# Sparse attention: the product by the inverse row sums on POOL, with the later work of a tile one step later

## The chip, the cores and the metric

The kernel runs on one core of a Trainium2 chip. The metric is the device time of one execution in microseconds (us), as the median of several runs. The core has five engines with queues of their own: TensorE (PE in the profile; its weight loads are listed apart as PEld), VectorE (DVE), ScalarE (ACT), GpSimd (POOL) and SyncE (SP), which here only issues DMAs. They meet by semaphores alone.

## The reference

The network has four layers on an input of 4 images of 56 x 56 pixels with 128 channels, all in float32: windowed attention, channel attention, sparse attention with an expert-choice layer, and self-attention with a recurrence. The change lies in sparse attention:

```python
spike_bool = _spike_indicators(x, Ws, bs)
mask = _sparse_mask(S, spike_bool)       # local window, every 64th key, first 4 keys
Q = x @ Wq + bq
K = x @ Wk + bk
V = x @ Wv + bv
scores = jnp.einsum('bid,bjd->bij', Q, K) * scale
scores = jnp.where(mask[None, :, :], scores, -jnp.inf)
w = jax.nn.softmax(scores, axis=-1)
w = jnp.nan_to_num(w, nan=0.0)
out = jnp.einsum('bij,bjd->bid', w, V)
return out @ Wo + bo
```

A token sees the 128 tokens before it and itself, every 64th token of its image and the first four, if they fired. Its weights are the exponentials of its scores divided by their sum. The change concerns that division.

## The kernel before

The stages run one after the other, with a barrier of all engines between them. The residual stays in SBUF, channels on the partitions. The sparse stage first makes Q, K and V times Wo, then the spikes and the mask; its last block is the loop that the change touches. It is written out in full, with no loop on the chip: 100 tiles (`MTILES`), 25 for each image, each of 128 queries (`ROWS`) and 308 keys (`COLS`): 256 local ones (`LOCAL`) and 52 that every query sees.

What happens to tile n, engine by engine:

- POOL, L1469: adds the band of the local window to the mask, 128 x 256, into one of three slots of `masked_band`. It may do so once the band of tile n-3 is used up.
- PE, `scores` (L1500, L1501): queries by the 256 local and the 52 other keys into one of two PSUM banks of `score_ps`.
- DVE, `add_band` (L1582): adds scores and masked band into one of four slots of `probs`, with the maximum of each row; then L1586, the negative maximum, one element per partition.
- ACT, `exponential` (L1544): the exponential in place, with the row sums.
- DVE, `normalise`: the sum is kept above 1e-30 (L1568), inverted (L1571), and L1573 multiplies the 308 columns of `probs` by the inverse, in place.
- PE, `turn` (L1508): three transposes of `probs` into `turned_ps`; ACT, `copy_turned` (L1551), copies them to SBUF.
- PE, `product` (L1518, L1521): two pieces of V and the values of the other keys by the turned weights, summed in PSUM.
- DVE, `add` (L1594): adds the result and the bias to the residual.

A float32 matmul has two passes here, each with a weight load of its own; a transpose has one.

The order on each engine is the order of the code: every engine has a loop over steps s, in which it does its parts for several tiles. A part cannot start before the one ahead of it in its queue. In step s PE does the scores of tile s, the turn of tile s-2 and the product of tile s-3; ACT copies tile s-2 and then does the exponential of tile s; DVE normalises tile s-1, does `add_band` of tile s and then adds tile s-3. SP loads the pieces of V into a ring of six slots, each as soon as the last tile that uses the slot's old piece has its product.

Of the kernel before, what the change touches and what calls it, by code (L numbers as in the profile page):

```python
# [15 lines left out]
ALU = mybir.AluOpType  # L16
# [993 lines left out]
def sparse_attention(nc, ctx, resid, io, ident, mean_w, eps):  # L1010
# [6 lines left out]
    ROWS = C  # L1017
    PER_IMAGE = -(-N // ROWS)
    MTILES = B * PER_IMAGE
    LOCAL = WINDOW + ROWS  # L1020
# [3 lines left out]
    COLS = LOCAL + GLOBALS  # L1024
# [153 lines left out]
    with ExitStack() as own:  # L1178
# [17 lines left out]
        start = sb1("start", [TILES, 1])  # L1196
# [195 lines left out]
    band = sb("band", [ROWS, LOCAL])  # L1392
# [3 lines left out]
    mask = sb("mask_wide", [ROWS, PADDED])  # L1396
    masked_band = sb("masked_band", [ROWS, 3, COLS])
    probs = sb("probs", [ROWS, 4, KEYS])
# [4 lines left out]
    row_inv = sb("row_inv", [ROWS, 4])  # L1403
# [54 lines left out]
    @block.gpsimd  # L1458
    def _(pool):
        nc.gpsimd.memset(ones_row[:, :], 1.0).then_inc(constants, 1)  # L1460
        nc.gpsimd.memset(probs[:, :, :], 0.0).then_inc(constants, 1)
        nc.gpsimd.memset(every_values[:, :, :], 0.0).then_inc(constants, 1)
        pool.wait_ge(band_in, 16)
        pool.wait_ge(mask_out_act, len(ACT_SPANS))
        pool.wait_ge(mask_out_dve, len(DVE_SPANS) + 4)
        for n in range(MTILES):
            at_least(pool, biased, n - 2)
            start = start_of(n)
            nc.gpsimd.tensor_tensor(masked_band[:, n % 3, 0:LOCAL], band[:, :], mask[:, start:start + LOCAL], ALU.add)                .then_inc(band_done, 1)  # L1469

    @block.sync
    def _(sp):
# [17 lines left out]
    @block.tensor  # L1490
    def _(pe):
        def scores(n):
            u, b, start, window = n % 2, n // PER_IMAGE, start_of(n), window_of(n)
            at_least(pe, biased, n - 1)
            if n == 0:
                pe.wait_ge(mask_out_act, len(ACT_SPANS))
                pe.wait_ge(mask_out_dve, len(DVE_SPANS) + 4)
            query = q_t[:, b * N + start:b * N + start + ROWS]
            s = score_ps[:, u, :]
            nc.tensor.matmul(s[:, 0:LOCAL], query, k_t[:, window:window + LOCAL], start=True, stop=True)  # L1500
            nc.tensor.matmul(s[:, LOCAL:COLS], query, k_every[:, b, :], start=True, stop=True)                .then_inc(scores_done, 1)  # L1501

        def turn(n):
            u = n % 2
            pe.wait_ge(probs_done, n + 1)
            at_least(pe, turned_out, n - 1)
            for x in range(3):
                mm = nc.tensor.transpose(turned_ps[:, u, x * ROWS:(x + 1) * ROWS],  # L1508
                                         probs[:, n % 4, x * C:(x + 1) * C], ident[:, :])
            mm.then_inc(turned, 1)  # L1510

        def product(n):
            u, b = n % 2, n // PER_IMAGE
            pe.wait_ge(turned_out, n + 1)
            at_least(pe, added, n - 1)
            for x, piece in enumerate(pieces_of(n)):
                pe.wait_ge(values_in[piece % RING], 16 * (piece // RING) + 16)
                nc.tensor.matmul(out_ps[:, u, 0:ROWS], values[:, piece % RING, :], weights_t[:, u, x, :],  # L1518
                                 start=(x == 0), stop=False)
            pe.wait_ge(every_in[b % 2], 32 * (b // 2) + 32)  # L1520
            nc.tensor.matmul(out_ps[:, u, 0:ROWS], every_values[:, b % 2, :], weights_t[:, u, 2, :],  # L1521
                             start=False, stop=True).then_inc(out_done, 1)

        pe.wait_ge(constants, 3)
        for k, (a, z) in enumerate(SPANS[:6]):
            nc.tensor.matmul(mask_bank(k)[:, 0:z - a], ones_row[:, :], local_mask[0:1, a:z], start=True, stop=True)                .then_inc(mask_done, 1)
        pe.wait_ge(mask_out_dve, len(DVE_SPANS))
        a, z = LAST_SPAN
        nc.tensor.matmul(out_ps[:, 1, 0:z - a], ones_row[:, :], local_mask[0:1, a:z], start=True, stop=True)
        nc.tensor.matmul(out_ps[:, 1, z - a:z - a + GLOBALS], ones_row[:, :], every_mask[:, :], start=True, stop=True)            .then_inc(mask_done, 1)  # L1530
        for s in range(MTILES + 3):
            if s < MTILES:
                scores(s)
            if 0 <= s - 2 < MTILES:
                turn(s - 2)
            if 0 <= s - 3 < MTILES:
                product(s - 3)

    @block.scalar
    def _(act):  # L1540
        def exponential(n):
            u = n % 4
            act.wait_ge(neg_done, n + 1)
            nc.scalar.activation(probs[:, u, 0:COLS], probs[:, u, 0:COLS], ACT.Exp, bias=neg_max[:, u:u + 1],  # L1544
                                 scale=SCALE, accum_out=row_sum[:, u:u + 1]).then_inc(exp_done, 1)

        def copy_turned(n):
            u = n % 2
            act.wait_ge(turned, n + 1)
            at_least(act, out_done, n - 1)  # L1550
            nc.scalar.activation(weights_t[:, u, :, :].rearrange("p x n -> p (x n)"), turned_ps[:, u, 0:3 * ROWS],  # L1551
                                 ACT.Copy).then_inc(turned_out, 1)

        for k, (a, z) in enumerate(ACT_SPANS):
            act.wait_ge(mask_done, k + 1)
            nc.scalar.activation(mask[:, a:z], mask_bank(k)[:, 0:z - a], ACT.Copy).then_inc(mask_out_act, 1)
        for s in range(MTILES + 2):
            if 0 <= s - 2 < MTILES:
                copy_turned(s - 2)
            if s < MTILES:  # L1560
                exponential(s)

    @block.vector
    def _(dve):
        def normalise(n):
            u = n % 4
            dve.wait_ge(exp_done, n + 1)
            nc.vector.tensor_scalar(row_inv[:, u:u + 1], row_sum[:, u:u + 1], 1e-30, None, ALU.max)\  # L1568
                .then_inc(sum_safe, 1)
            dve.wait_ge(sum_safe, n + 1)  # L1570
            nc.vector.reciprocal(row_inv[:, u:u + 1], row_inv[:, u:u + 1]).then_inc(inv_done, 1)  # L1571
            dve.wait_ge(inv_done, n + 1)
            nc.vector.tensor_scalar(probs[:, u, 0:COLS], probs[:, u, 0:COLS], row_inv[:, u:u + 1], None,  # L1573
                                    ALU.mult).then_inc(probs_done, 1)

        def add_band(n):
            u = n % 4
            dve.wait_ge(scores_done, n + 1)
            at_least(dve, turned, n - 3)
            dve.wait_ge(band_done, n + 1)  # L1580
            nc.vector.memset(gate[:, :], 0.0)
            nc.vector.tensor_tensor_reduce(probs[:, u, 0:COLS], score_ps[:, n % 2, 0:COLS], masked_band[:, n % 3, :],  # L1582
                                           1.0, -3e38, ALU.add, ALU.max, row_max[:, u:u + 1]).then_inc(biased, 1)
            dve.wait_ge(biased, n + 1)

            nc.vector.tensor_scalar(neg_max[:, u:u + 1], row_max[:, u:u + 1], NEG / 10, -SCALE, ALU.max, ALU.mult)\  # L1586
                .then_inc(neg_done, 1)

        def add(n):
            dve.wait_ge(out_done, n + 1)  # L1590
            skip = n % PER_IMAGE * ROWS - start_of(n)
            start = n // PER_IMAGE * N + start_of(n)
            at = resid[:, start + skip:start + ROWS]
            nc.vector.scalar_tensor_tensor(at, out_ps[:, n % 2, skip:ROWS], bo[:, 0:1], at, ALU.add, ALU.add)\  # L1594
                .then_inc(added, 1)

        dve.wait_ge(constants, 3)
        dve.wait_ge(loaded, 5 * 16)
        for k, (a, z) in enumerate(DVE_SPANS):
            dve.wait_ge(mask_done, k + 4)  # L1600
            nc.vector.tensor_copy(mask[:, a:z], mask_bank(k + 3)[:, 0:z - a]).then_inc(mask_out_dve, 1)
        dve.wait_ge(mask_done, 7)
        a, z = LAST_SPAN
        nc.vector.tensor_copy(mask[:, a:z], out_ps[:, 1, 0:z - a]).then_inc(mask_out_dve, 1)
        for u in (0, 1, 2):
            nc.vector.tensor_copy(masked_band[:, u, LOCAL:COLS], out_ps[:, 1, z - a:z - a + GLOBALS])\
                .then_inc(mask_out_dve, 1)
        for s in range(MTILES + 3):
            if 0 <= s - 1 < MTILES:
                normalise(s - 1)  # L1610
            if s < MTILES:
                add_band(s)
            if 0 <= s - 3 < MTILES:
                add(s - 3)


def expert_choice(nc, ctx, resid, io, ident, mean_w, eps):
# [1230 lines left out]
```

## Time and profile before

| | |
|---|---|
| runs | 3153.03, 3139.04, 3151.21 us; median 3151.21 |
| the profiled execution | 3148.86 us |
| its span, first to last instruction | 3147.0 us |
| mean granted TensorE clock | 0.959 |
| busy share of the span: PE, PEld, DVE, ACT, POOL | 90%, 65%, 72%, 56%, 25% |
| the loop of sparse attention | about 1463 to 1675 us of the span |

The busy shares are averages over very different stages; the loop is some 7% of the span and has to be read by itself. Matmuls overlap each other, so a busy PE is not a PE at its peak, and for PE the starts of its weight loads tell more than its busy time. In the rows "idle before" is the time for which an engine stood still ahead of an instruction, and behind the arrow stands what ended it.

### The profile page before, as it was taken

Reading aid. Unit: us, or ns where it says so; the run is one execution under the profiler, and the core shown is the slowest. Engines: PE = TensorE matmul, PEld = TensorE weight load, DVE = VectorE, ACT = ScalarE, POOL = GpSimd, SP = SyncE. Lnnn points to the kernel's source line nnn. Section 1 sums busy time; section 2 is a strip of 40 time slices with the busy share of each in tenths; the row PEclk is TensorE's granted clock in tenths of the full one; section 3 lists DMA queues with packets and bytes.
Section 4 is the critical chain, followed back from the end, with each engine's and each line's share of the span. In section 5 each row is a group of like instructions: output and inputs, shape, how many; then the busy total and the mean of one; then the engine's idle time right before and its main releaser. Section 6 shows DMA issues by size and latency. Waiting matters only on the chain. (4 is left out here: it accounts for less than half of the span.)

```text
span 3147.0 us, 60845 instructions
## 1 busy us (share of the span) xinstructions
PE 2840.3 (90%) x15930; PEld 2039.1 (65%) x15930; DVE 2270.8 (72%) x7001; ACT 1763.0 (56%) x4108; POOL 784.0 (25%) x882
## 2 busy tenths in 40 slices
PE   6799998699999999998888777789999999999897
PEld 4477775355555555455775554379888888888646
DVE  4599995588787878366775523778888888888653
ACT  2499993355555555355446521755555555555474
POOL 5388882022333232211330100300020010200100
PEclk9899999799999999999999898999999999999898
DMA  8622224401010100030110172521222222212102
GB/s 238 198 67 67 67 67 124 128 17 31 16 33 18 33 12 18 8 84 18 37 36 9 55 277 103 144 68 55 69 68 59 72 60 58 78 51 62 39 0 82
DMA packets 270062, 214.31 MB, mean 68 GB/s; under 512 B 54126, under 2 KB 246917, under 8 KB 268034
## 3 DMA queue, kind: packets, MB, share of 16 engines
q1 hardware_dynamic: 265378, 195.05, 20.9%
q0 software_dynamic: 4560, 17.79, 2.1%
q8 instruction: 55, 0.90, 0.1%
q14 instruction: 69, 0.57, 0.1%
HBM read 130.06 MB, written 67.33 MB: 63 GB/s over the span
## 5 line engine op out<-in xcount | busy, mean ns | idle before, releaser
L2413 ACT ACTIVATE self_whole<-self_score_ps,self_shift 128x448 f32<-128x448 f32 (+1 forms) x700 | 445.2, 636 | 390.3 <-PE self_score_ps L2335 352.5
L927 PE MATMUL chan_out_ps<-chan_probs,chan_scaled 128*128 128x448 f32 (+1 forms) x1400 | 644.6, 544 | 10.8 <-ACT chan_part L991 9.6
L2354 PE MATMUL self_out_ps<-self_probs,self_key 128*128 128x448 f32 (+1 forms) x2100 | 550.3, 371 | 14.5 <-DVE self_probs L2456 14.1
L2335 PE MATMUL self_score_ps<-self_zt,self_key_t 128*128 128x448 f32 (+1 forms) x2100 | 550.9, 371 | 11.6 <-DMA self_key_t<-self_zt 11.6
L948 DVE TENSOR_SCALAR_CACHE_REDUCE chan_probs<-chan_score_ps 128x448 f32<-128x448 f32 (+1 forms) x700 | 426.9, 621 | 152.8 <-PE chan_score_ps L916 137.4
L916 PE MATMUL chan_score_ps<-chan_g_row,chan_f_cols 96*128 96x448 f32 (+1 forms) x700 | 493.2, 712 | 20.5 <-DMA chan_values<-hh_scratch 17.1
L2456 DVE TENSOR_TENSOR self_probs<-self_whole,self_probs 128x448 fp32r<-128x448 f32 (+1 forms) x700 | 456.6, 652 | 23.9
L2354 PEld LDWEIGHTS self_out_ps<-self_probs,self_key 128*128 128x128 f32 (+1 forms) x2100 | 393.3, 189 | 64.1 <-DVE self_probs L2456 18.4
L2335 PEld LDWEIGHTS self_score_ps<-self_zt,self_key_t 128*128 128x128 f32 x2100 | 394.3, 190 | 57.7 <-issue 21.9
L985 ACT ACTIVATE chan_probs<-chan_probs,chan_neg_max 128x3136 f32<-128x3136 f32 (+1 forms) x100 | 291.0, 2910 | 206.6 <-DVE chan_neg_max L955 206.6
L2454 DVE CAST self_probs<-self_whole 128x448 fp32r<-128x448 f32 (+1 forms) x700 | 294.8, 421 | 116.0 <-ACT self_whole L2413 100.8
L927 PEld LDWEIGHTS chan_out_ps<-chan_probs,chan_scaled 128*128 128x128 f32 (+1 forms) x1400 | 263.7, 191 | 170.2 <-issue 139.9
L1007 POOL TENSOR_TENSOR resid<-resid,chan_part 128x448 f32<-128x448 f32 x196 | 221.1, 1135 | 519.1 <-ACT chan_part L991 519.0
L569 POOL TENSOR_TENSOR window_probs<-window_probs,window_row_inv 112x560 f32<-112x560 f32 x224 | 247.6, 1122 | 68.3 <-DVE window_row_inv L655 68.3
L916 PEld LDWEIGHTS chan_score_ps<-chan_g_row,chan_f_cols 96*128 96x128 f32 (+1 forms) x700 | 134.0, 192 | 165.8 <-issue 111.8
L683 ACT ACTIVATE window_probs<-window_probs,window_neg_max 112x280 f32<-112x280 f32 x448 | 231.0, 521 | 13.8 <-DVE window_neg_max L649 13.7
L642 DVE CUSTOM_DVE_ANT_0 window_probs<-window_score_ps,window_bias 112x280 f32<-112x280 f32 x448 | 184.1, 445 | 6.1 <-issue 4.3
L596 PE MATMUL window_turned_ps<-ident,window_probs 112*100 112x112 f32 x1344 | 173.7, 266 | 4.4 <-POOL window_probs L569 2.1
L991 ACT ACTIVATE chan_part<-chan_out_ps 128x448 f32<-128x448 f32 x196 | 103.2, 532 | 130.6 <-PE chan_out_ps L927 128.9
L2269 POOL DMA_DIRECT2D self_inverse_row<-self_inverse_t x3 | 1.7, 551 | 624.4 <-ACT self_inverse_t L2425 624.4
L596 PEld LDWEIGHTS window_turned_ps<-ident,window_probs 112*100 112x100 f32 x1344 | 132.6, 130 | 30.4 <-issue 19.6
L2413 ACT ACTIVATION_READ_ACCUMULATOR self_whole<-self_score_ps,self_shift 128x1 f32 (+1 forms) x700 | 134.6, 192 | 0.0
(326 smaller groups left out, 4353.2 us busy)
## 6 DMA issues: line engine op xcount, KB each, us to landing
expert_mlp_w<-in_weight SPq DMA_DIRECT2D x32, 1024.0 KB, 9.6
self_key_t<-self_zt SPq DMA_DIRECT2D x192, 128.0 KB, 2.2
self_key<-self_z SPq DMA_DIRECT2D x192, 128.0 KB
window_values<-window_strip SPq DMA_DIRECT2D x112, 150.0 KB
self_z<-self_in_z SPq DMA_DIRECT2D x28, 448.0 KB
window_strip<-window_v POOLq DMA_DIRECT2D x16, 630.0 KB, 7.3
sparse_values<-sparse_v SPq DMA_DIRECT2D x108, 64.0 KB, 1.8
resid<-in_x SPq DMA_DIRECT2D x4, 1568.0 KB, 15.3
```

The lines of the kernel that those rows point to most:

```text
L569: nc.gpsimd.tensor_tensor(part, part, inverse, ALU.mult).then_inc(probs_done, 1)
L596: mm = nc.tensor.transpose(turned_ps[:, h % 2, x * TILE:(x + 1) * TILE], probs[:, u, h, x * LOT:(x + 1) * LOT], ident[0:TILE, 0:TILE])
L683: e = nc.scalar.activation(probs[:, u, h, 0:KEYS], probs[:, u, h, 0:KEYS], ACT.Exp, bias=neg_max[:, u, h:h + 1], accum_out=row_sum[:, u, h ...
L916: nc.tensor.matmul(score_ps[0:rows_of(t), k % SBANKS, 0:CHUNK], f_cols[:, u, at:at + rows_of(t)], g_row[:, image_of(t) % 2, c * CHUNK:(c + ...
L927: mm = nc.tensor.matmul(out_ps[:, n % 2, 0:CHUNK], scaled[0:rows_of(t), u, m, :], probs[0:rows_of(t), u, m, c * CHUNK:(c + 1) * CHUNK], st ...
L948: nc.vector.tensor_scalar(probs[rows, u, m, c * CHUNK:(c + 1) * CHUNK], score_ps[rows, k % SBANKS, 0:CHUNK], -1.0, None, ALU.mult, ALU.min ...
L985: nc.scalar.activation(probs[rows, u, m, :], probs[rows, u, m, :], ACT.Exp, bias=neg_max[rows, u, m:m + 1], scale=-1.0, accum_out=row_sum[ ...
L2335: mm = nc.tensor.matmul(score_ps[:, c, 0:CHUNK], key_t[:, u, k, :], zt[:, q, bass.ds(b * N + (c0 + c) * CHUNK, CHUNK)], start=(x == 0), st ...
L2354: mm = nc.tensor.matmul(out_ps[:, c, 0:CHUNK], key[0:rows, u, k, :], probs[0:rows, u, q, c, :], start=(first and x == 0), stop=(last and x ...
L2413: nc.scalar.activation(whole[0:rows, c, :], score_ps[0:rows, c, 0:CHUNK], ACT.Exp, bias=shift[0:rows, 0:1], accum_out=sums[0:rows, u, c:c ...
L2454: nc.vector.tensor_copy(probs[0:rows, u, 0, c, :], whole[0:rows, c, :]).then_inc(hi_done, 1)
L2456: nc.vector.tensor_tensor(probs[0:rows, u, 1, c, :], whole[0:rows, c, :], probs[0:rows, u, 0, c, :].bitcast(FP32), ALU.subtract)\
```

## The change

POOL gets a second instruction per tile: the product of the 308 columns of `probs` by the inverse sums, with the inverse as an operand that is read again for every column. It is queued behind the band's sum two tiles ahead: step s of POOL is the band of tile s and the product of tile s-2. VectorE's `normalise` becomes `invert` and keeps the floor and the reciprocal only; it now stands behind `add_band` of the same step. Turn, copy, product and add move one step later on their engines, so the pipeline has one step more. Nothing else of the program differs: the expert layer that the title of the change names is in both kernels.

```diff
-        for n in range(MTILES):
+        def mask_band(n):
             at_least(pool, biased, n - 2)
             start = start_of(n)
-            nc.gpsimd.tensor_tensor(masked_band[:, n % 3, 0:LOCAL], band[:, :], mask[:, start:start + LOCAL], ALU.add)                .then_inc(band_done, 1)
+            nc.gpsimd.tensor_tensor(masked_band[:, n % 3, 0:LOCAL], band[:, :], mask[:, start:start + LOCAL], ALU.add)\
+                .then_inc(band_done, 1)
+
+        def normalise(n):
+            u = n % 4
+            pool.wait_ge(inv_done, n + 1)
+            nc.gpsimd.tensor_tensor(probs[:, u, 0:COLS], probs[:, u, 0:COLS],
+                                    row_inv[:, u:u + 1].to_broadcast([ROWS, COLS]), ALU.mult).then_inc(probs_done, 1)
+        for s in range(MTILES + 2):
+            if s < MTILES:
+                mask_band(s)
+            if 0 <= s - 2 < MTILES:
+                normalise(s - 2)
...
-        for s in range(MTILES + 3):
+        for s in range(MTILES + 4):
             if s < MTILES:
                 scores(s)
-            if 0 <= s - 2 < MTILES:
-                turn(s - 2)
             if 0 <= s - 3 < MTILES:
-                product(s - 3)
+                turn(s - 3)
+            if 0 <= s - 4 < MTILES:
+                product(s - 4)
...
-        for s in range(MTILES + 2):
-            if 0 <= s - 2 < MTILES:
-                copy_turned(s - 2)
+        for s in range(MTILES + 3):
+            if 0 <= s - 3 < MTILES:
+                copy_turned(s - 3)
...
-        def normalise(n):
+        def invert(n):
...
-            dve.wait_ge(inv_done, n + 1)
-            nc.vector.tensor_scalar(probs[:, u, 0:COLS], probs[:, u, 0:COLS], row_inv[:, u:u + 1], None,
-                                    ALU.mult).then_inc(probs_done, 1)
...
-        for s in range(MTILES + 3):
-            if 0 <= s - 1 < MTILES:
-                normalise(s - 1)
+        for s in range(MTILES + 4):
             if s < MTILES:
                 add_band(s)
-            if 0 <= s - 3 < MTILES:
-                add(s - 3)
+            if 0 <= s - 1 < MTILES:
+                invert(s - 1)
+            if 0 <= s - 4 < MTILES:
+                add(s - 4)
```

On VectorE one step in the middle of the loop stood like this before (`sparse_row_sum` and `sparse_row_inv` are the sums and their inverses; an ISA row is L1582 and the read of its accumulator):

```order
L1568 TENSOR_SCALAR sparse_row_inv<-sparse_row_sum 128x1
L1571 RECIPROCAL sparse_row_inv<-sparse_row_inv 128x1
L1573 TENSOR_SCALAR sparse_probs<-sparse_probs,sparse_row_inv 128x308
L1581 MEMSET sparse_gate 1x1
L1582 ISA sparse_probs,sparse_row_max<-sparse_score_ps,sparse_masked_band 128x308
L1582 ISA sparse_row_max 128x1
L1586 TENSOR_SCALAR sparse_neg_max<-sparse_row_max 128x1
L1594 SCALAR_TENSOR_TENSOR resid<-sparse_out_ps,sparse_bo,resid 128x128
```

The product of tile s-1 stands ahead of the band and maximum of tile s. In the changed kernel the same step of VectorE is this (line numbers are those of the changed file):

```order
L1590 MEMSET sparse_gate 1x1
L1591 ISA sparse_probs,sparse_row_max<-sparse_score_ps,sparse_masked_band 128x308
L1591 ISA sparse_row_max 128x1
L1595 TENSOR_SCALAR sparse_neg_max<-sparse_row_max 128x1
L1580 TENSOR_SCALAR sparse_row_inv<-sparse_row_sum 128x1
L1583 RECIPROCAL sparse_row_inv<-sparse_row_inv 128x1
L1603 SCALAR_TENSOR_TENSOR resid<-sparse_out_ps,sparse_bo,resid 128x128
```

The product is gone from VectorE, and the band and maximum of tile s stand ahead of the floor and reciprocal of tile s-1. On POOL a single row of 100 equal instructions (L1469) stood for the whole loop; in the middle of it there now stands:

```order
L1469 TENSOR_TENSOR sparse_masked_band<-sparse_band,sparse_mask_wide 128x256
L1475 TENSOR_TENSOR sparse_probs<-sparse_probs,sparse_row_inv 128x308
L1469 TENSOR_TENSOR sparse_masked_band<-sparse_band,sparse_mask_wide 128x256
L1475 TENSOR_TENSOR sparse_probs<-sparse_probs,sparse_row_inv 128x308
L1469 TENSOR_TENSOR sparse_masked_band<-sparse_band,sparse_mask_wide 128x256
```

Band and product alternate, the band of tile s ahead of the product of tile s-2. On TensorE the order within a step stays scores, turn, product; only the tiles of the last two are one further back.

## Rows read from the trace of the kernel before

**Rows 1.** Busy time per engine, 200 us inside the sparse loop; columns in first line
```profile
core 0: us, PE busy (x) PEld busy (x) DVE busy (x) ACT busy (x) POOL busy (x), PEclk, DMA share, GB/s
1466.00:1666.00 200.00, 174.16 (x1246) 156.89 (x1245) 145.64 (x771) 97.96 (x288) 70.03 (x96) 1.00 0.12 35
```

**Rows 2.** Waits in that stretch: who for whom, us in total, times, longest
```profile
DVE sparse_row_inv L1568 <- ACT sparse_probs L1544: 44.9, 97, 0.7
PEld sparse_turned_ps L1508 <- DVE sparse_probs L1573: 37.7, 95, 0.7
PE sparse_turned_ps L1508 <- DVE sparse_probs L1573: 25.7, 95, 0.6
```

**Rows 3.** Timeline of one tile: start us, duration us, engine, line, operation, out<-in
```profile
1560.00 0.47 DVE L1582 CUSTOM_DVE_ANT_0 sparse_probs<-sparse_score_ps,sparse_masked_band 128x308 f32<-128x308 f32 x1
...
1560.41 0.53 PEld L1518 LDWEIGHTS sparse_out_ps<-sparse_weights_t,sparse_values 128*128 128x128 f32 x4
...
1560.52 0.15 DVE L1586 TENSOR_SCALAR sparse_neg_max<-sparse_row_max 128x1 f32<-128x1 f32 x1
...
1560.59 0.34 DVE L1594 SCALAR_TENSOR_TENSOR resid<-sparse_out_ps,sparse_bo,resid 128x128 f32<-128x128 f32 x1
1560.70 0.55 ACT L1544 ACTIVATE sparse_probs<-sparse_probs,sparse_neg_max 128x308 f32<-128x308 f32 x1 [1.05 <-DVE sparse_neg_max L1586]
...
1561.07 0.30 PEld L1500 LDWEIGHTS sparse_score_ps<-sparse_k_t,sparse_q_t 128*128 128x128 f32 x2
...
1561.25 0.47 ACT L1551 ACTIVATE sparse_weights_t<-sparse_turned_ps 128x384 f32<-128x384 f32 x1
...
1561.38 0.15 DVE L1568 TENSOR_SCALAR sparse_row_inv<-sparse_row_sum 128x1 f32<-128x1 f32 x1 [0.45 <-ACT sparse_probs L1544]
1561.40 0.41 PEld L1501 LDWEIGHTS sparse_score_ps<-sparse_k_every,sparse_q_t 128*128 128x128 f32 x2
...
1561.77 0.38 DVE L1573 TENSOR_SCALAR sparse_probs<-sparse_probs,sparse_row_inv 128x308 f32<-128x308 f32 x1
1562.07 0.47 DVE L1582 CUSTOM_DVE_ANT_0 sparse_probs<-sparse_score_ps,sparse_masked_band 128x308 f32<-128x308 f32 x1
...
1562.20 0.31 PEld L1508 LDWEIGHTS sparse_turned_ps<-ident,sparse_probs 128*128 128x128 f32 x3 [0.39 <-DVE sparse_probs L1573]
```

**Rows 4.** POOL by group; L2126 from its line's view: ns min/median/max
```profile
L569 POOL TENSOR_TENSOR window_probs<-window_probs,window_row_inv 112x560 f32<-112x560 f32 x224 | 247.6, 1122 | 68.3 <-DVE window_row_inv L655 68.3
L1007 POOL TENSOR_TENSOR resid<-resid,chan_part 128x448 f32<-128x448 f32 x196 | 221.1, 1135 | 519.1 <-ACT chan_part L991 519.0
L1469 POOL TENSOR_TENSOR sparse_masked_band<-sparse_band,sparse_mask_wide 128x256 f32<-128x256 f32 x100 | 72.8, 729 | 134.5 <-DVE sparse_row_max L1582 129.2 <-DVE sparse_masked_band L1606 5.3
...
L2289 POOL TENSOR_TENSOR resid<-resid,self_raw 128x448 f32<-128x448 f32 x21 | 26.8, 1277 | 1.6
...
L2126 POOL TENSOR_TENSOR self_zt<-self_ln_normed,self_in_one x28: 932/934/1250, 1967.9 to 2045.0; 128x448 f32 x24, 128x448 fp32r<-128x448 f32 x4
```

**Rows 5.** VectorE beside POOL elsewhere: timelines; L397, L642 by line, ns min/median/max
```profile
4.52 13.01 POOL L298 MEMSET window_k_t<- 128x15500 f32 x1
16.02 0.15 DVE L391 TENSOR_SCALAR window_offset<-window_offset 128x1 f32<-128x1 f32 x1
16.21 1.57 DVE L397 TENSOR_SCALAR window_in_normed<-resid,window_factor,window_offset 128x448 f32<-128x448 f32 x1
...
137.23 3.75 DVE L649 TENSOR_SCALAR window_neg_max<-window_row_max 112x4 f32<-112x4 f32 x1
...
L397 DVE TENSOR_SCALAR window_in_normed<-resid,window_factor,window_offset x28: 494/504/1567, 16.2 to 111.4; 128x448 f32<-128x448 f32 x28
...
L642 DVE CUSTOM_DVE_ANT_0 window_probs<-window_score_ps,window_bias x448: 439/444/454, 126.1 to 480.8; 112x280 f32<-112x280 f32 x150
```

**Rows 6.** DMA issues of the page: operation, count, KB each, us to landing
```profile
sparse_values<-sparse_v SPq DMA_DIRECT2D x108, 64.0 KB, 1.8
```

## The prediction

> **What bounds the kernel now.** Only the main loop of sparse attention changes, so I read that loop and nothing else. First the table of stretches, for the size and the engines: in 200 us of the loop TensorE is busy 174 us, its weight loads 157, VectorE 146, ScalarE 98, POOL 70, at a granted clock of 1.00, which is 2.4 GHz [rows 1]. No engine is full, so something waits in every tile. Then the waits of the same stretch, for who waits for whom [rows 2]: VectorE's floor of the row sum for ScalarE's exponential, 97 times, and TensorE's weight load of the turn for VectorE's product, 95 times. Each is about once a tile, so a ring of engines sets the pace. Then one tile in order of time, for the ring itself [rows 3]. The reader is to see there: the band-and-maximum instruction (L1582) starts at 1560.00, the exponential (L1544) at 1560.70, the row sum's floor (L1568) at 1561.38, the product (L1573) at 1561.77, and the next tile's L1582 at 1562.07. VectorE stands idle from the end of its add (L1594, 1560.59 + 0.34) to 1561.38, because the product of tile s stands ahead of L1582 of tile s+1 in its queue. The ring closes within one tile, so a tile costs 0.70 + 0.68 + 0.39 + 0.30 = 2.07 us whatever TensorE does. TensorE only follows: its turn (L1508) starts its loads at 1562.20, just behind the product.
>
> **What is left when the ring is cut.** TensorE's own floor per tile comes from the starts of the weight loads [rows 3]. The product's six loads run from 1560.41 to 1561.07: 0.66, or 0.11 each. The first 256-column pass of the scores then takes until the loads of L1501 start at 1561.40: 0.33, load included. Its second pass, as long as the first without its load, 0.33 - 0.11 = 0.22, lasts to 1561.62. The second load of L1501, whose own pass is short, takes 0.11 more. The three loads of the turn take 3 x 0.11 = 0.33 when nothing holds them. Together 1.65 us. So 2.07 - 1.65 = 0.42 us of a tile is waiting, and the row of waits says the same: 37.7 us in 95 tiles, 0.40 each [rows 2]. That is what the change can win, and no more, as long as no other engine needs over 1.65 us a tile.
>
> **Part by part.** *VectorE.* It loses the 0.38 us product and does L1582 first. What remains in sequence: L1582 to the negative maximum 0.52, on to the next instruction 0.07, floor and reciprocal 0.39, add 0.34: 1.32 us [rows 3], under 1.65. *ScalarE.* One instruction of each kind as before: exponential and copy, from 1560.70 to 1561.72, 1.02 us. *POOL.* It keeps the band's sum, 0.73 us, and gains 100 products of 128 x 308 with a broadcast operand. No row has that size; two have the form. 112 x 560 takes 1122 ns and 128 x 448 takes 934 ns [rows 4], a slope of 188/112 = 1.68 ns per element, so 308 give 1122 - 252 x 1.68 = 699 ns. Lower bound: in plain proportion to the first row, 617. Upper bound: the line through the two forms with full operands, 729 ns at 256 and 1135 at 448 [rows 4], gives 839. I take 0.70, since the broadcast rows are the nearest in form. POOL then has 0.73 + 0.70 = 1.43 us a tile (1.35 to 1.57): second after TensorE, still hidden.
>
> *The waits added.* POOL waits for the reciprocal of tile s-2, and the band's sum of tile s+1 is queued behind that product; L1582 of tile s+1 needs the sum. That makes a new ring, but over two tiles: product 0.70, sum 0.73, L1582 with the next 0.59, floor and reciprocal 0.39: 2.41, or 1.21 per tile. *The later turn.* From the scores of a tile to its turn there are now three tiles, 4.95 us at the floor. The way is 0.70 (L1582 to exponential), 0.68, 0.39, 0.70: 2.47; with the longest queueing on the way (a foreign L1582 0.52, a band's sum 0.73, a copy 0.47) 4.19. It fits, so I expect TensorE not to wait there. *Buffers.* The four slots of the probabilities: L1582 of tile s waits for the turn of tile s-4, which stands one tile earlier on TensorE; no cost. *SP.* The load of a piece of V waits for the product of the tile that last used its slot and is wanted four tiles later, 6.6 us, against 1.8 us to landing [rows 6]; no cost. *The ends.* One more step of the pipeline, and a product of 0.70 in place of 0.38 on the last tile's way. Between nothing (loads hidden by other tiles) and a whole step plus 0.32, 1.97; I take 0.8, nearer the low end, since TensorE has the other tiles' turns and products to do in that step.
>
> **Sum.** 95 tiles lose 37.7 us of waiting, the ends cost 0.8: -36.9. The profiled execution took 3148.86 us around a span of 3147.0: 3148.86 - 36.9 = 3112.0. The median of the runs shown is 2.35 us above that execution, so counted from it 3114.3. I forecast 3113. The forecast's own range is 3107 to 3119, from 42 us won (0.42 in all 100 tiles) to 30, before the scatter of runs.
>
> **Rivals.** *B, TensorE keeps part of the wait.* The matmuls' own row says 25.7 us where the loads' row says 37.7 [rows 2]; what lies between is time in which a matmul was still draining, and the turn's loads may not move up into it. For it: two views of one wait differ by 12 us. Against it: the loads inside the tile follow each other every 0.11 us under running matmuls. Price: 3148.9 - 25.7 + 0.8 = 3124.
>
> *C, POOL becomes the bound.* For it: the same 128 x 448 sum takes 1135 ns in one stage and 1277 in another [rows 4], a stretch of 1.125. With the upper bound of the product: (0.73 + 0.84) x 1.125 = 1.76 us a tile. Against it: L1469 already runs beside VectorE's add and takes 729. Price: 0.31 x 95 - 0.8 = 28.7 won: 3120.
>
> *D, the ring closes elsewhere,* and the change doesn't do what it says. The nearest place is ScalarE, where the exponential of tile s stands behind the copy of tile s-3, which waits for POOL's product: exponential 0.68, floor and reciprocal 0.39, product 0.70, turn and its drain about 0.6, copy 0.47 are 2.84 over three tiles, 0.95 each. It would have to double. Price: little won, 3140 to 3149.
>
> *E, VectorE is shut out by POOL: slower.* The trace shows the mechanism plainly [rows 5]. While POOL's L298 runs to 17.53, VectorE's 128 x 448 tensor_scalar at 16.21 takes 1.57 us where such a one otherwise takes 0.50 (median). At 137.23 one of 112 x 4 takes 3.75 us, longer than three of POOL's products there (L569, 1.12 each [rows 4]). In the changed loop two tensor_scalars per tile (negative maximum, floor) meet a POOL that is busy 1.43 of 1.65 us. If each waits out half a POOL instruction, VectorE needs 1.32 + 2 x 0.35 = 2.02 us a tile, and little is won; from 0.38 each it is slower than before; if VectorE and POOL simply take turns, 1.32 + 1.43 = 2.75, 68 us lost: 3217. Against it stands one row: L391, a tensor_scalar of one element per partition as the two in question are, ran at 16.02 beside the same L298 in 0.15 us, the time that such a one takes in the loop [rows 3]. L1582 and the add have one operand in PSUM, and L642, the same instruction in the window stage, takes 439 to 454 ns throughout [rows 5]. The row decides for me, but L298 only writes, and POOL's two instructions read.
>
> By the Trainium skill, "SBUF — State Buffer", section "Who interferes with whom", VectorE and GpSimd share one port pair as an exclusive lock; tensor_scalar can take it in a two-port mode, and an instruction with at most one SBUF input outside these modes does not contend. The trace agrees for L397 and L642; the page does not say whether one element suffices for the mode. By the lock alone the time would be that of E; by the row of L391 it is the forecast's.
>
> **How the numbers follow.** Forecast 0.66, B 0.13, C 0.06, D 0.06, E 0.09 (two thirds of it slower by more than the bound). A measurement of this kernel can tell about 0.5%, 16 us, from no change; the three runs shown spread over 14, the lowest 9.8 below the profiled execution. Forecast, B and C are faster by over 0.5%: 0.85. D and a third of E are the same: 0.09. Slower: 0.06. The range for 8 in 10 holds the forecast's own range, B and C with the scatter: from 3107 - 9 = 3098 to B's 3124 + 7 (half of 14) = 3131. With the scatter the forecast alone would have 3098 to 3126.
>
> **What would show it.** Right: the loads of the turn wait for POOL's product for under 5 us in the whole loop; the band-and-maximum instruction starts every 1.65 to 1.70 us; POOL's product lasts 0.62 to 0.84; the negative maximum stays at 0.15; in the loop the loads of TensorE are busy 95% or more. B would show as turn loads that still start 0.2 to 0.3 us late with POOL's product long done; C as POOL without idle time; E as tensor_scalars of over 0.2 us. The forecast is wrong if a tile takes over 1.80 us, or if another stage moves by more than 3 us.

## The result and the profile after

The changed kernel takes 3107.72 us (median of four runs, 3102.18 to 3113.59); the kernel before 3150.15 us. The ratio is 0.987, with a 95% interval of 0.9852 to 0.9887. Run again beside the later experiments it took 3098.85 us and the ratio was 0.984 (0.9823 to 0.9856). The forecast was 3113, from 3098 to 3131. The profiled execution of the changed kernel took 3109.88 us around a span of 3108.1.

First the stretch, for the engines: 150 us inside the loop of the changed kernel, with the columns of [rows 1].

```profile
1479.00:1629.00 150.00, 149.85 (x1208) 144.89 (x1207) 113.15 (x658) 96.25 (x282) 130.27 (x189) 1.00 0.16 45
```

The weight loads of TensorE are busy 97% of the time, where before it was 78% [rows 1]; matmuls cover the whole stretch. One engine is full now, and it is TensorE. Then the waits of that stretch, in the form of [rows 2].

```profile
ACT sparse_weights_t L1563 <- PE sparse_turned_ps L1520: 52.9, 91, 0.6
DVE sparse_probs L1591 <- issue: 22.9, 91, 0.4
POOL sparse_probs L1475 <- DVE sparse_row_inv L1583: 21.1, 89, 1.7
...
PEld sparse_turned_ps L1520 <- POOL sparse_probs L1475: 0.3, 1, 0.3
```

ScalarE, VectorE and POOL wait now, each about once a tile; TensorE's loads of the turn wait once, 0.3 us, where they waited 95 times and 37.7 us [rows 2]. Last the timeline of one tile, as in [rows 3].

```profile
1560.38 0.47 DVE L1591 CUSTOM_DVE_ANT_0 sparse_probs<-sparse_score_ps,sparse_masked_band 128x308 f32<-128x308 f32 x1 [0.25 <-issue]
...
1560.90 0.15 DVE L1595 TENSOR_SCALAR sparse_neg_max<-sparse_row_max 128x1 f32<-128x1 f32 x1
...
1560.97 0.14 DVE L1580 TENSOR_SCALAR sparse_row_inv<-sparse_row_sum 128x1 f32<-128x1 f32 x1
1561.08 0.30 PEld L1512 LDWEIGHTS sparse_score_ps<-sparse_k_t,sparse_q_t 128*128 128x128 f32 x2
1561.11 0.54 ACT L1556 ACTIVATE sparse_probs<-sparse_probs,sparse_neg_max 128x308 f32<-128x308 f32 x1
...
1561.39 0.70 POOL L1475 TENSOR_TENSOR sparse_probs<-sparse_probs,sparse_row_inv 128x308 f32<-128x308 f32 x1 [0.22 <-DVE sparse_row_inv L1583]
1561.41 0.41 PEld L1513 LDWEIGHTS sparse_score_ps<-sparse_k_every,sparse_q_t 128*128 128x128 f32 x2
...
1561.67 0.38 PEld L1520 LDWEIGHTS sparse_turned_ps<-ident,sparse_probs 128*128 128x128 f32 x3
...
1561.99 0.47 DVE L1591 CUSTOM_DVE_ANT_0 sparse_probs<-sparse_score_ps,sparse_masked_band 128x308 f32<-128x308 f32 x1 [0.32 <-issue]
...
1562.02 0.53 PEld L1530 LDWEIGHTS sparse_out_ps<-sparse_weights_t,sparse_values 128*128 128x128 f32 x4
...
1562.68 0.30 PEld L1512 LDWEIGHTS sparse_score_ps<-sparse_k_t,sparse_q_t 128*128 128x128 f32 x2
```

The band and maximum starts 1.61 us after the one before it, not 2.07 [rows 3]. The floor of the row sum follows the negative maximum at once, because it belongs to a tile whose exponential is long done. TensorE's phases, from load to load, are 0.33 + 0.26 for the scores, 0.35 for the turn and 0.66 for the product: 1.60 us. The loop's length runs from the start of its first mask matmul to the end of its last add, here in the kernel before and in the changed one:

```profile
1457.87 1.03 PE L1526 MATMUL sparse_score_ps<-sparse_local_mask,sparse_ones_row 1*128 1x512 bf16 x2 [6.66 <-POOL sparse_every_values L1462]
...
1674.40 0.28 DVE L1594 SCALAR_TENSOR_TENSOR resid<-sparse_out_ps,sparse_bo,resid 128x64 f32<-128x64 f32 x1 [0.49 <-PE sparse_out_ps L1521]
```

```profile
1470.23 1.03 PE L1538 MATMUL sparse_score_ps<-sparse_local_mask,sparse_ones_row 1*128 1x512 bf16 x2 [6.62 <-POOL sparse_every_values L1462]
...
1639.15 0.28 DVE L1603 SCALAR_TENSOR_TENSOR resid<-sparse_out_ps,sparse_bo,resid 128x64 f32<-128x64 f32 x1 [0.50 <-PE sparse_out_ps L1533]
```

It took 216.8 us and takes 169.2. It gained 47.6 us.

The span lost only 38.9, because all other stages together took 2938.9 us, 8.7 more than in the profiled execution of before (2930.2). Most of it, 6.0 us, is in channel attention, far ahead of the loop. Here is that stage's window, from its first matmul to its last, with the columns of [rows 1]: the kernel before, the same kernel in another run, and the changed one.

```profile
600.00:1316.00 716.00, 701.61 (x2100) 396.36 (x2100) 538.81 (x1700) 394.00 (x396) 220.00 (x195) 0.98 0.08 20
```

```profile
604.00:1328.00 724.00, 709.62 (x2100) 400.05 (x2100) 538.90 (x1700) 393.95 (x395) 219.76 (x195) 0.97 0.07 20
```

```profile
606.00:1328.00 722.00, 707.44 (x2100) 399.06 (x2100) 539.21 (x1700) 394.03 (x395) 220.11 (x195) 0.97 0.07 20
```

The stage lasts 716, 724 and 722 us. The granted clock (third from the end) is 0.98 in the first and 0.97 in the other two. Two runs of one kernel differ here by as much as the two kernels.

### The profile page after: what moved, and what is told of

The parts are those of the page before. It is cut to its first block and busy times, and to the rows that moved or that the text cites. A ratio compares the mean times of both kernels' runs of the same rounds, so it can differ in the third digit from the quotient of the medians.

```text
span 3108.1 us, 60845 instructions
## 1 busy us (share of the span) xinstructions
PE 2824.4 (91%) x15930; PEld 2035.6 (65%) x15930; DVE 2242.3 (72%) x6901; ACT 1764.5 (57%) x4108; POOL 851.0 (27%) x982
## 5 line engine op out<-in xcount | busy, mean ns | idle before, releaser
L642 DVE CUSTOM_DVE_ANT_0 window_probs<-window_score_ps,window_bias 112x280 f32<-112x280 f32 x448 | 184.2, 445 | 6.2 <-issue 4.6
```

## The experiments

*Tile* is the time from one band and maximum to the next: the median where nearly all tiles agree, and in no_later_turn, two_wide, order_apart and both_two_wide, where they don't, the mean of the tenth to the ninetieth. *Loop* is the time from the first mask matmul to the last add, *rest* the span without the loop; all three are of the profiled execution. The ratio is to the kernel before, timed beside each run, with its 95% interval; a run without one was executed once. The kernel before stood at 3153.3 us beside the first four experiments, at 3151.4 beside the next four and at 3157.8 in one run beside the last.

| run | time, us | ratio | tile | loop | rest |
|---|---|---|---|---|---|
| before | 3150.15 | | 2.073 | 216.8 | 2930.2 |
| changed | 3107.72 | 0.987 (0.9852 to 0.9887) | 1.606 | 169.2 | 2938.9 |
| before_again | 3157.28 | | 2.072 | 216.8 | 2938.7 |
| order_only | 3109.99 | 0.986 (0.9823 to 0.9895) | 1.650 | 173.4 | 2936.5 |
| pool_only | 3121.36 | 0.990 (0.987 to 0.993) | 1.756 | 185.5 | 2932.5 |
| no_later_turn | 3124.32 | 0.991 (0.9877 to 0.9941) | 1.808 | 190.0 | 2937.9 |
| two_wide | 3109.27 | | 1.604 | 169.6 | 2937.8 |
| product_in_three | 3115.38 | | 1.758 | 185.5 | 2928.1 |
| order_apart | 3104.77 | 0.985 (0.9825 to 0.987) | 1.603 | 168.9 | 2937.5 |
| after_again | 3098.85 | 0.984 (0.9823 to 0.9856) | 1.606 | 169.2 | 2926.7 |
| both_two_wide | 3109.80 | | 1.681 | 177.4 | 2930.6 |

The loop is read to a few tenths of a us; the rest moves over 12 us, whichever kernel runs. So the experiments are judged by the tile and the loop.

**before_again**, the kernel before once more.

> The kernel before, once more, for a second trace. Theory R (the ring of one tile, VectorE to ScalarE and back, set the pace): a tile of the sparse loop takes 2.07 us again. On the rest of the program: if the 12 us by which the stages ahead of the loop were slower in the changed kernel's trace come from TensorE's granted clock and not from the change, those stages move by some us here too, by as much as their granted clock moves, with not one instruction changed. If they come from the change, this trace shows them as the first one of before did, within 2 us.

The loop came out at 216.8 us again, and the rest at 2938.7 in place of 2930.2, with no instruction changed. So the slower stages beside the faster loop are not shown to be the change's doing. The changed kernel once more, *after_again*, was expected with a loop of 169.2 us within 0.3, a rest of 2930 to 2940 and a ratio of 0.985 to 0.988. The loop was 169.2 again; the rest, 2926.7, and the ratio, 0.984, fell just below what was expected.

**order_only**, the new order with the later step, but the product back on VectorE. The main lines that differ from the changed kernel:

```diff
-            if 0 <= s - 2 < MTILES:
-                normalise(s - 2)
...
             nc.vector.reciprocal(row_inv[:, u:u + 1], row_inv[:, u:u + 1]).then_inc(inv_done, 1)
+            dve.wait_ge(inv_done, n + 1)
+            nc.vector.tensor_scalar(probs[:, u, 0:COLS], probs[:, u, 0:COLS], row_inv[:, u:u + 1], None,
+                                    ALU.mult).then_inc(probs_done, 1)
```

> The shifted order alone: as the changed kernel, but the product by the inverse sums stays on VectorE, behind the reciprocal; POOL does the band alone. Theory R (the order cut the ring; what counts after that is TensorE's floor of 1.60 us): VectorE then needs 0.52 + 0.07 + 0.39 + 0.30 + 0.28 = 1.56 to 1.62 us a tile, so a tile takes 1.60 to 1.64 and the time is 3108 to 3112 us, the same as the changed kernel. Rival V (the gain came from taking 0.38 us off VectorE, the order alone is worth nothing): 2.07 us a tile, about 3150 us.

43.4 of the 47.6 us come from the order alone, that is from VectorE's new order and the later step together. A tile takes 1.65 us, a little over the 1.60 to 1.64 expected. What is left is VectorE's row, as the timeline of one tile shows.

```profile
1559.62 0.47 DVE L1585 CUSTOM_DVE_ANT_0 sparse_probs<-sparse_score_ps,sparse_masked_band 128x308 f32<-128x308 f32 x1
...
1560.18 0.73 POOL L1469 TENSOR_TENSOR sparse_masked_band<-sparse_band,sparse_mask_wide 128x256 f32<-128x256 f32 x1 [0.92 <-DVE sparse_row_max L1585]
...
1560.58 0.50 DVE L1576 TENSOR_SCALAR sparse_probs<-sparse_probs,sparse_row_inv 128x308 f32<-128x308 f32 x1
...
1561.00 0.34 DVE L1597 SCALAR_TENSOR_TENSOR resid<-sparse_out_ps,sparse_bo,resid 128x128 f32<-128x128 f32 x1
...
1561.27 0.47 DVE L1585 CUSTOM_DVE_ANT_0 sparse_probs<-sparse_score_ps,sparse_masked_band 128x308 f32<-128x308 f32 x1
```

The product takes 0.50 us where it took 0.38 [rows 3]. It starts while POOL's band runs and ends 0.17 us after the band's end (1561.08 and 1560.91). At the end of the loop, where POOL has no band left, the product takes 0.38, and the last two periods are 1.53.

**order_apart**, order_only with POOL's band held until VectorE's product is done.

```diff
         def mask_band(n):
+            at_least(pool, probs_done, n - 3)
```

> The shifted order with the product on VectorE (order_only), but POOL's band of a tile also waits until VectorE's product of the tile four before is done, so that it starts behind that product and not under it. In order_only the product took 0.50 us where it ran under POOL's band and 0.38 us in the kernel before. Theory that the 1.65 us a tile of order_only are VectorE's row with that product held up by the port pair: the product comes back to 0.38 us, VectorE's row falls below TensorE's, a tile takes 1.605 to 1.61 us, and the time is 3106 to 3109 us, level with the changed kernel without any product on POOL. Rival, that VectorE's row is 1.65 us long by itself: 1.65 us a tile and 3110 to 3113 us. If the band now lands on another instruction of VectorE (the copy of the inverse sums or the largest-of-band), that one is stretched instead and a tile takes 1.65 us or more.

The timeline of a tile:

```profile
1559.52 0.72 POOL L1470 TENSOR_TENSOR sparse_masked_band<-sparse_band,sparse_mask_wide 128x256 f32<-128x256 f32 x1 [0.88 <-DVE sparse_probs L1577]
...
1559.64 0.47 DVE L1586 CUSTOM_DVE_ANT_0 sparse_probs<-sparse_score_ps,sparse_masked_band 128x308 f32<-128x308 f32 x1
...
1560.60 0.38 DVE L1577 TENSOR_SCALAR sparse_probs<-sparse_probs,sparse_row_inv 128x308 f32<-128x308 f32 x1
...
1561.13 0.73 POOL L1470 TENSOR_TENSOR sparse_masked_band<-sparse_band,sparse_mask_wide 128x256 f32<-128x256 f32 x1 [0.88 <-DVE sparse_probs L1577]
1561.25 0.47 DVE L1586 CUSTOM_DVE_ANT_0 sparse_probs<-sparse_score_ps,sparse_masked_band 128x308 f32<-128x308 f32 x1
```

One added wait brings the product back to 0.38 us and the tile to 1.61. A loop of 168.9 us is level with the changed kernel's 169.2, and POOL multiplies nothing. The rival, that VectorE's row was 1.65 us by itself, falls: for ten early periods VectorE works without a pause at 1.53 us a tile, until TensorE holds it at 1.61. The band now lies beside the band and maximum, which reads PSUM and stays at 0.47.

**pool_only**, the product on POOL in the old order: the floor ahead of the next tile's band and maximum, turn and product of TensorE not moved. VectorE's part, as it differs from the changed kernel; POOL's product stands one step earlier too:

```diff
-            if s < MTILES:
-                add_band(s)
             if 0 <= s - 1 < MTILES:
                 invert(s - 1)
-            if 0 <= s - 4 < MTILES:
-                add(s - 4)
+            if s < MTILES:
+                add_band(s)
+            if 0 <= s - 3 < MTILES:
+                add(s - 3)
```

> The move alone: the product on POOL (band of tile s, then product of tile s-1), but the old order: VectorE inverts tile s-1 ahead of the band and maximum of tile s, and turn, copy, product and add stand one step earlier, as before. Theory R: the ring of one tile is still closed, only shorter by the product: 0.70 + 0.68 + 0.29 = 1.67 to 1.70 us a tile, 7 to 10 us slower than the changed kernel, about 3116 us. Rival V: all of the gain, 1.60 us a tile, 3108 us.

The ring stays closed within one tile, as its timeline shows:

```profile
1562.19 0.15 DVE L1580 TENSOR_SCALAR sparse_row_inv<-sparse_row_sum 128x1 f32<-128x1 f32 x1 [0.52 <-ACT sparse_probs L1556]
...
1562.56 0.48 DVE L1591 CUSTOM_DVE_ANT_0 sparse_probs<-sparse_score_ps,sparse_masked_band 128x308 f32<-128x308 f32 x1
...
1563.27 0.55 ACT L1556 ACTIVATE sparse_probs<-sparse_probs,sparse_neg_max 128x308 f32<-128x308 f32 x1 [0.58 <-DVE sparse_neg_max L1595]
...
1563.95 0.15 DVE L1580 TENSOR_SCALAR sparse_row_inv<-sparse_row_sum 128x1 f32<-128x1 f32 x1 [0.45 <-ACT sparse_probs L1556]
...
1564.32 0.48 DVE L1591 CUSTOM_DVE_ANT_0 sparse_probs<-sparse_score_ps,sparse_masked_band 128x308 f32<-128x308 f32 x1
```

0.71 + 0.68 + 0.37 = 1.76 us: the ring of before without VectorE's product. That is more than the 1.67 to 1.70 expected: I had taken about 0.30 for the last step; floor, reciprocal and the start of the next take 0.37.

**no_later_turn**, the changed kernel with turn, copy, product and add one step earlier again.

```diff
-            if 0 <= s - 3 < MTILES:
-                turn(s - 3)
-            if 0 <= s - 4 < MTILES:
-                product(s - 4)
+            if 0 <= s - 2 < MTILES:
+                turn(s - 2)
+            if 0 <= s - 3 < MTILES:
+                product(s - 3)
```

> The changed kernel, but turn, copy, product and add stay at their old steps (tile s-2 and s-3 on TensorE). VectorE's order and POOL's as changed. Theory R with its condition that the way from the scores to the turn must fit into the steps between: from the band and maximum of tile n+1 to the turn of tile n lie 0.59 + 0.18 + 0.23 + 0.70 + 0.05 = 1.75 us, from that turn to the band and maximum of tile n+3 0.35 + 0.66 + 0.60 + 0.30 = 1.91; together 3.66 over two tiles, 1.83 each: 22 us slower than the changed kernel, about 3130 us, with TensorE waiting 0.2 us a tile at the turn for POOL. Rival V: the later steps are not needed, 1.60 us a tile, 3108 us.

The waits of the same 150 us, in the form of [rows 2]:

```profile
PEld sparse_turned_ps L1520 <- POOL sparse_probs L1475: 13.6, 42, 0.3
PE sparse_turned_ps L1520 <- POOL sparse_probs L1475: 8.3, 42, 0.2
```

The turn waits for POOL in every second tile, and tiles take 1.61 and 2.0 us by turns, 1.81 in the mean. With the product on POOL the step later is worth 20.8 us of the loop. The new order with the product on VectorE and without the later step was not run. An estimate by the sum above, with order_only's 1.51 us from the band and maximum to just behind the product (1559.62 to 1561.08, and 0.05) in place of 1.75, gives (1.51 + 1.91) / 2 = 1.71 us a tile, so the order may need the later step as well.

**product_in_three**, POOL's product as three instructions.

```diff
-            nc.gpsimd.tensor_tensor(probs[:, u, 0:COLS], probs[:, u, 0:COLS],
-                                    row_inv[:, u:u + 1].to_broadcast([ROWS, COLS]), ALU.mult).then_inc(probs_done, 1)
+            for x in range(3):
+                nc.gpsimd.tensor_tensor(probs[:, u, x * C:(x + 1) * C], probs[:, u, x * C:(x + 1) * C],
+                                        row_inv[:, u:u + 1].to_broadcast([ROWS, C]), ALU.mult).then_inc(probs_done, 1)
...
-            pe.wait_ge(probs_done, n + 1)
+            pe.wait_ge(probs_done, 3 * n + 3)
```

> The changed kernel, but POOL's product is done in three instructions of 128 columns (384 columns in place of 308; the others are zeros). By the two lengths seen on POOL each takes about 0.18 + 128 x 0.00168 = 0.40 us, so that POOL works 0.73 + 1.19 = 1.92 us a tile (1.76 if they overlap where they stand back to back). Theory that POOL's 1.43 us a tile were 0.17 us from the bound: POOL now sets the period, 1.76 to 1.92 us a tile, the waits of the turn's loads for POOL's product come back, and the time is 3124 to 3139 us. Rival, that POOL has more room than its busy time shows: 1.61 us a tile and 3108 us.

The row of the stretch, with the columns of [rows 1]:

```profile
1479.00:1629.00 150.00, 150.00 (x1112) 139.25 (x1111) 99.08 (x596) 96.90 (x258) 150.00 (x342) 1.00 0.15 42
```

POOL (fifth) is busy all 150 us, and a tile takes 1.758 us, the low end of the theory. The room that the changed kernel has on POOL is small: 130.3 of 150 us are used there. The time of one run, 3115.4, lies below the 3124 to 3139 expected, since that run's rest was 2928.1, the second lowest of all.

**two_wide**, the changed kernel with the negative maximum on two columns, the second a constant.

```diff
-            nc.vector.tensor_scalar(neg_max[:, u:u + 1], row_max[:, u:u + 1], NEG / 10, -SCALE, ALU.max, ALU.mult)\
+            nc.vector.tensor_scalar(neg_max[:, u, :], row_max[:, u, :], NEG / 10, -SCALE, ALU.max, ALU.mult)\
```

> The changed kernel, but the negative maximum (a tensor_scalar of VectorE on one element a partition, 0.154 us in the changed kernel) works on two columns, the second of them constant and used by nobody. Theory that one element doesn't ask for the port pair that VectorE and POOL share and two elements do: wherever it falls under POOL's band or product (POOL works 87% of the stretch) it waits for that instruction's end, so its mean goes from 0.15 to 0.4 us or more, the exponent and all behind it come as much later, VectorE fills up, and a tile takes 1.75 to 1.95 us: 3122 to 3142 us. Rival, that an instruction so small is not held up whatever its width: 0.15 to 0.16 us, a tile at 1.60 to 1.61 us and about 3108 us as before.

By line, the negative maximum of the changed kernel and of this one (ns shortest/median/longest):

```profile
L1595 DVE TENSOR_SCALAR sparse_neg_max<-sparse_row_max x100: 153/154/155, 1477.5 to 1634.8; 128x1 f32<-128x1 f32 x100
```

```profile
L1596 DVE TENSOR_SCALAR sparse_neg_max<-sparse_row_max x100: 168/549/747, 1475.3 to 1633.0; 128x2 f32<-128x2 f32 x100
```

The second column, which costs 0.01 us by itself, makes the instruction wait for POOL: 63 of the 100 are held, and 35 that start in the last 0.09 us of a POOL instruction run in 0.17. That half of the theory holds. The other half falls: a tile stays at 1.604 us, since VectorE has room for what it adds, 0.30 us in the mean and 0.40 in the median.

**both_two_wide**, two_wide with the floor of the row sums on two columns as well.

```diff
-            nc.vector.tensor_scalar(row_inv[:, u:u + 1], row_sum[:, u:u + 1], 1e-30, None, ALU.max)\
+            nc.vector.tensor_scalar(row_inv[:, u, :], row_sum[:, u, :], 1e-30, None, ALU.max)\
```

> As two_wide, with the floor of the row sums also on two columns, so that both small tensor_scalars of a tile ask for the shared port pair. In two_wide the negative maximum took 0.55 us (median) in place of 0.15 and lasted to the end of the POOL instruction beside it, but a tile stayed at 1.604 us, since VectorE had 0.28 us of room. The floor stands right behind it. Theory of rival E in full: the floor is held up by the next POOL instruction too, 0.3 to 0.6 us, VectorE's row becomes 1.32 + 0.40 + 0.3 to 0.6 = 2.0 to 2.3 us, and a tile takes that: the loop grows by 40 to 70 us, and the time is 3145 to 3178 us, about as slow as the kernel before or slower. Rival, that POOL falls idle as soon as VectorE is late (its product waits for the reciprocal) and so lets the floor through: the floor stays near 0.15 us in most tiles, a tile takes 1.65 to 1.75 us, and the time is 3112 to 3123 us.

The timeline of a tile:

```profile
1556.97 0.73 POOL L1471 TENSOR_TENSOR sparse_masked_band<-sparse_band,sparse_mask_wide 128x256 f32<-128x256 f32 x1
...
1557.00 0.73 DVE L1582 TENSOR_SCALAR sparse_row_inv<-sparse_row_sum 128x2 f32<-128x2 f32 x1
...
1557.76 0.17 DVE L1585 RECIPROCAL sparse_row_inv<-sparse_row_inv 128x1 f32<-128x1 f32 x1
...
1558.01 0.70 POOL L1477 TENSOR_TENSOR sparse_probs<-sparse_probs,sparse_row_inv 128x308 f32<-128x308 f32 x1 [0.30 <-DVE sparse_row_inv L1585]
...
1558.62 0.17 DVE L1597 TENSOR_SCALAR sparse_neg_max<-sparse_row_max 128x2 f32<-128x2 f32 x1
1558.67 0.73 POOL L1471 TENSOR_TENSOR sparse_masked_band<-sparse_band,sparse_mask_wide 128x256 f32<-128x256 f32 x1
1558.69 0.73 DVE L1582 TENSOR_SCALAR sparse_row_inv<-sparse_row_sum 128x2 f32<-128x2 f32 x1
```

Neither expectation is right as it stands. The floor is held for POOL's whole band (to 1557.73, the band ends at 1557.70), as rival E said. But POOL's product needs the reciprocal behind that floor, so POOL falls idle for 0.30 us, and the next negative maximum (1558.62) starts only 0.09 us before that product's end (1558.71) and runs in 0.17. The two engines settle into a turn of 1.69 us in most tiles (1.68 in the mean), within the rival's 1.65 to 1.75, and the loop loses 8.2 us, not 40 to 70.

## Why the prediction was right, and where it was off

*The ring, and what follows it: right.* The loop was bound by a ring within a tile and is bound by TensorE now (loads 97% busy, prediction 95% or more). pool_only shows the ring with one link shortened, order_only shows it cut. That TensorE is the bound now is borne out by two runs whose other engines have other work: order_apart, with nothing but the band on POOL, and two_wide, with a longer row on VectorE, have the same 1.606 us in the median.

*Which part does it: not asked.* The sum treats order and move as one. The order gives 43.4 us; the move to POOL adds 4.2 on top, and order_apart gets as much with a wait. The move in the old order gives 31.3, through a shorter ring.

*TensorE's floor, 1.65 us: 0.05 too high.* The failing term is the second pass of the 256-column scores and the second load of L1501, taken as 0.22 + 0.11 = 0.33. From the first load of L1513 to the turn it is 0.26; the turn is 0.35 in place of 0.33. So a tile takes 1.606 and not 1.65, and lies below the 1.65 to 1.70 that the prediction named as a sign of being right.

*The wait of 0.40 a tile in 95 tiles: too small.* Measured is 2.073 - 1.606 = 0.467 in 99 periods, 46.2 us in place of 37.7. Of the 8.5 us between, 6.7 are the size (37.7 / 95 = 0.397, so 0.070 x 95: the floor, and the row of waits that I took in place of 2.07 - 1.65 = 0.42), and 1.9 the four periods outside the stretch that I left out.

*The first tiles: not in the sum.* The first seven periods of the changed loop take 1.28 to 1.54 us, together 1.8 us less than seven of 1.606; in the kernel before they took 2.07 to 2.08 already, and one period in the middle 2.30, 0.2 us too long. In the first three TensorE's scores alone come every 1.28 us, at a granted clock of 0.50 (1.2 GHz), as in the 7 us before, of which TensorE was busy 4.6; in the next three POOL is busy without a pause at 1.34 to 1.37.

*The ends, a cost of 0.8: about right.* From the last band and maximum to the end of the last add the changed kernel takes 5.15 us, the one before 4.59: a cost of 0.56. So 46.2 + 1.8 + 0.2 - 0.6 = 47.6, against the 36.9 of the sum.

*POOL's product: right.* 0.702 us by line, 0.70 taken; POOL is second after TensorE. Rival C falls: POOL is idle for 20 of 150 us, and back to back, at the loop's start, its two instructions take 1.34 to 1.37 us, not 1.76. But it isn't far from true: 384 columns in three pieces make POOL the bound, at 1.758 us a tile.

*VectorE, 1.32 us: too high.* In both_two_wide, where nothing but that floor holds it, a turn of 1.69 us has a floor of 0.73 in place of 0.15, so the row without waiting is 1.11. The terms that were too long are floor and reciprocal, 0.39, which went to the start of the product, and the add, 0.34, which the next instruction doesn't wait out; here they take 0.27 (without the hold) and 0.26. Of the 0.50 us of room that this leaves, two_wide used 0.30 without a cost.

*The later turn, three tiles: right,* 0.3 us of waiting in the whole loop; without it 13.6 in 150 us. *B* falls with the 97%; *D* with the tile of 1.606.

*E, VectorE shut out by POOL: rightly set aside, for the reason given.* The single row of a one-element tensor_scalar beside L298 [rows 5] decided. In the changed kernel 98 of the 100 negative maxima start under POOL's band, which reads, and all took 153 to 155 ns; with two columns they took up to 747. So what one row beside an instruction that only writes had suggested holds beside one that reads. The price for E was too high: VectorE's row is 1.11, and POOL waits for VectorE in this loop, so being shut out limits itself (both_two_wide: 8.2 us).

The prediction left open whether one element suffices. The Trainium skill, "VectorE: DVE Perf Modes", section "What auto-detection actually checks", asks for outermost non-unit dimensions of source and destination that are both even or equal, for the mode that takes both ports. Two columns meet that, and the runs show them waiting. One column has no dimension above one, and the section doesn't say what follows; the runs here show no waiting for it.

*The time: nearer than its sum, by luck.* The forecast of 3112.0 for the profiled execution met 3109.9, yet the loop gained 10.7 us more than said and the rest ran 8.7 slower; the two nearly cancel. By my own test (another stage moving by over 3 us) the forecast would be wrong. That test was too narrow: in before_again the rest is over 8 us longer with nothing changed, and the granted clock of channel attention is lower, as in the changed kernel. Where the dips of the clock come from is not settled here.

## What to carry to other kernels

Where one engine closes a ring within a tile, first change the order so that the link which waits stands behind the next tile's start; only then ask whether the work must move to another engine. Here the order, with the later step, gave 43 of 48 us, and what moving the work gave on top could be had by shifting POOL's band in time. And take a loop's gain from its own stretch: the medians of whole runs here move by more than the difference between the variants.

## What the runs showed of the hardware

A tensor_scalar of VectorE with both sides in SBUF waits for a POOL instruction that is already running when it has two columns (0.168 us free, up to 0.747) or 308 (0.38 free, 0.50 held), but not when it has one (0.153 to 0.155, 98 of 100 begun under POOL's band). The held ones end 0.03 us (two columns) and 0.18 us (308, median) after POOL's instruction; one of two columns that begins in the last 0.09 us takes no longer than a free one. POOL's product with a broadcast operand follows the line that I drew through two other sizes: 0.702 us for 308 columns, and 0.404 for 128 (0.40 expected).
